# Second cross attention opened on half of its first unit, and doubled context tiles turned whole, in a two-layer decoder on eight cores

## What was changed

It acts in three places. (1) The three `y` jobs of the second sequence turn tiles which GpSimd has copied twice side by side (`ytd`, 125 by 128, kept in the space of W1): four transposes of a 128-column tile in place of eight fp32 products with the identity; they are issued at other slots, and GpSimd's split of the keys, which overwrites that space, waits for them. (2) The second cross attention takes only two blocks of maxima ahead of its loop. The first six slots hold half of the first unit each: two key tiles by 224 columns; the other two blocks' maxima are six reductions of 500 columns in the loop, turned before slot 6. The exponentials of step 2 go to a third buffer, and the values of steps 0 and 1 are issued at slots 9 and 11. (3) The last three `v` jobs are issued earlier, in places that `keep_clock` filled.

```diff
 class Background:
-    BANKS = {"k": (1, 6, 0, 1, 0, 1), "y": (1, 0, 4, 2, 2, 2), "v": (3, 5, 3, 7, 7, 7)}
+    BANKS = {"k": (1, 6, 0, 1, 0, 1), "y": (1, 0, 4, 2, 2, 2), "v": (3, 5, 3, 3, 7, 6)}
...
+            elif i >= NKC:
+                pe.wait_ge(self.y_doubled, 1)
+                for j in range(4):
+                    last = nc.tensor.transpose(ps[:, bank, TT * j:TT * j + TT],
+                                               self.K.ytd[:, 4 * (i - NKC) + j, :, :].rearrange("p a c -> p (a c)"),
+                                               self.K.ident[0:TT, 0:TT])
...
-    def pool_split(self, pool, n_keys):
+    def pool_split(self, pool, n_keys, n_turned):
         nc, K = self.K.nc, self.K
         pool.wait_ge(self.high_done, n_keys)
+        pool.wait_ge(self.mm_done, n_turned)
...
+    def pool_double(self, pool):
+        K = self.K
+        pool.wait_ge(self.y_scaled[1], 1)
+        K.nc.gpsimd.tensor_copy(K.ytd, self.batch(K.ytw, 1).unsqueeze(2).broadcast_to([TT, NTT, 2, CTX_C])
+                                ).then_inc(self.y_doubled, 1)
...
 class CrossAttention:
+        self.groups = len(layer.BLOCKS)
+        self.more = self.groups - UNITS
+        self.early = STEP_T * UNIT_STEPS if self.more else 0
...
+        if n < self.early:
+            half, pair = divmod(n, NTT // 2)
+            if pair == 0:
+                pe.wait_ge(self.row_done, self.row_count(half + 1))
+            self.layer.pe_half_scores(out, half, pair).then_inc(self.sc_done, 1)
+            return
...
                 if at_end:
-                    self.pe_max_rows(pe, w + 1)
+                    self.pe_max_rows(pe, w + self.more + 1)
                 else:
+                    if self.early and STEP_T * st + i == NTT // 2 - 1:
+                        self.pe_max_rows(pe, 1)
                     for n in self.maxima(w, k, i):
                         self.pe_max(pe, n)
...
-                if st >= 1 and (at_end or i == 1 and (k < UNIT_STEPS - 1 or w + 1 == UNITS)):
+                if st < UNIT_STEPS and self.early:
+                    if (k, i) in ((2, 1), (2, 3)):
+                        for half in range(2):
+                            self.pe_values(pe, i // 2, half)
+                elif st >= 1 and (at_end or i == 1 and (k < UNIT_STEPS - 1 or w + 1 == UNITS)):
...
 class StackedLayer:
-    FIRST_BLOCKS = (0, 2, 1, 3)
+    FIRST_BLOCKS = (0, 1)
     BLOCK = BR
-    BLOCKS = [[UC * w + BR * b for b in range(NBLK)] for w in range(UNITS)]
-    MAX_FIRST, MAX_AT = 3, (((1, 1, 1, 1), (1, 1, 1, 1), (1, 1, 1, 1)),) * UNITS
+    BLOCKS = [[0, BR], [2 * BR, 3 * BR]] + [[UC * w + BR * b for b in range(NBLK)] for w in range(1, UNITS)]
+    MAX_FIRST = 2
+    MAX_AT = (((1, 1, 1, 1), (1, 2, 2, 2), (2, 2, 1, 1)), ((1, 1, 1, 1), (1, 2, 1, 1), (1, 2, 1, 1))) + (
+        ((1, 1, 1, 1), (1, 1, 1, 1), (1, 1, 1, 1)),) * 2
...
+    def pe_half_scores(self, out, half, pair):
+        nc, K = self.K.nc, self.K
+        for j in range(2):
+            t = 2 * pair + j
+            last = nc.tensor.matmul(out[:, self.GC * j:self.GC * j + self.GC], K.KS[:, half, TT * t:TT * t + TT],
+                                    K.Q[:, self.GC * half:self.GC * half + self.GC], start=True, stop=True, skip_group_check=True)
+        return last
...
-    xa0 = CrossAttention(K, "xa0", 32 ** -0.5, xl0, bg, ((0, 2, 0), (1, 1, 0), (1, 1, 1)))
+    xa0 = CrossAttention(K, "xa0", 32 ** -0.5, xl0, bg, ((0, 2, 0), (1, 0, 1), (1, 2, 0)))
...
         @block.gpsimd
             xl0.pool_ones(pool, 0)
+            bg.pool_double(pool)
+            pool.wait_ge(bg.y_doubled, 1)
             xl0.pool_ones(pool, 1)
...
         @block.tensor
             xl1.pe_bias(pe)
-            K.keep_clock(1, 5)
+            pe.wait_ge(moe0.acc_done, 6)
+            bg.pe(pe, 1)
             ln_x3.pe(pe)
             K.keep_clock(1, 3)
             xl1.pe_queries(pe)
+            bg.pe(pe, 1)
             K.keep_clock(1, 5)
             xa1.pe_first_max(pe, 0)
+            pe.wait_ge(bg.high_done, len(bg.jobs) - 2)
             xa1.pe_first_max(pe, 1)
+            pe.wait_ge(xl1.qs_done, NB)
             bg.pe(pe, 1)
-            pe.wait_ge(xl1.qs_done, NB)
-            K.keep_clock(xl1.Q_BANK, 4)
-            xa1.pe_first_max(pe, 2)
-            bg.pe(pe, 1)
-            xa1.pe_first_max(pe, 3)
-            K.keep_clock(xl1.Q_BANK, 5)
-            pe.wait_ge(xa1.first_max, 3)
-            bg.pe(pe, 1)
+            pe.wait_ge(bg.high_done, len(bg.jobs) - 1)
+            K.keep_clock(7, 10)
             xa1.pe_max_rows(pe, 0)
```

More of the change, by code:

```diff
@@ L471, in __init__ @@
         self.var_ready, self.rstd_ready = s("bg_var_ready"), s("bg_rstd_ready")
-        self.y_scaled = [s(f"bg_y_scaled_{u}") for u in range(NB)]
+        self.y_scaled, self.y_doubled = [s(f"bg_y_scaled_{u}") for u in range(NB)], s("bg_y_doubled")
         self.split_high, self.split_low = s("bg_split_high"), s("bg_split_low")
@@ L516, in pe @@
                                             start=True, stop=True, skip_group_check=True)
+            elif i >= NKC:
[4 more added lines that the diff above has]
+                                               self.K.ident[0:TT, 0:TT])
             else:
-                pe.wait_ge(self.y_scaled[i // NKC], 1 if i // NKC else i + 1)
+                pe.wait_ge(self.y_scaled[0], i + 1)
                 for j in range(4):
@@ L603, in pool_scale @@
     def pool_scale(self, pool):
+        K = self.K
         pool.wait_ge(self.rstd_ready, 2)
-        self.K.nc.gpsimd.tensor_tensor(self.batch(self.K.ytw, 1), self.batch(self.y, 1), along(self.row(2, 1), CTX_C),
-                                       ALU.mult).then_inc(self.y_scaled[1], 1)
+        K.nc.gpsimd.tensor_tensor(self.batch(K.ytw, 1), self.batch(self.y, 1), along(self.row(2, 1), CTX_C),
+                                  ALU.mult).then_inc(self.y_scaled[1], 1)
+    def pool_double(self, pool):
+        K = self.K
+        pool.wait_ge(self.y_scaled[1], 1)
+        K.nc.gpsimd.tensor_copy(K.ytd, self.batch(K.ytw, 1).unsqueeze(2).broadcast_to([TT, NTT, 2, CTX_C])
+                                ).then_inc(self.y_doubled, 1)
 class CrossAttention:
@@ L661, in max_of @@
     def max_of(self, n):
-        w = next(w for w in range(1, UNITS) if n < self.max_count(w + 1))
+        w = next(w for w in range(1, self.groups) if n < self.max_count(w + 1))
         return w, n - self.max_count(w)
@@ L669, in maxima @@
         done = self.layer.MAX_FIRST + sum(at[:slot])
-        return range(done, min(done + at[slot], self.max_count(UNITS)))
+        return range(done, min(done + at[slot], self.max_count(self.groups)))
     def pe_max(self, pe, n):
@@ L688, in pe_max_rows @@
         if w == 0:
-            pe.wait_ge(self.first_max, NBLK)
+            pe.wait_ge(self.first_max, len(self.layer.BLOCKS[0]))
         else:
@@ L693, in pe_max_rows @@
             pe.wait_ge(self.row_done, self.row_count(w))
-            if w >= 2:
-                pe.wait_ge(self.layer.finished, w - 1)
+            if w - self.more >= 2:
+                pe.wait_ge(self.layer.finished, w - self.more - 1)
         n, rows = len(self.layer.BLOCKS[w]), self.layer.BLOCK
@@ L705, in pe_scores @@
             pe.wait_ge(self.exp_done, n - len(self.SCORE_BANKS) + 1)
+        out = K.ps[0:TT, self.SCORE_BANKS[n % len(self.SCORE_BANKS)], 0:UC]
+        if n < self.early:
[4 more added lines that the diff above has]
+            return
         if t == 0:
-            pe.wait_ge(self.row_done, self.row_count(w + 1))
+            pe.wait_ge(self.row_done, self.row_count(w + self.more + 1))
             for r in self.layer.scores_ready(w):
                 pe.wait_ge(*r)
-        last = self.layer.pe_scores(K.ps[0:TT, self.SCORE_BANKS[n % len(self.SCORE_BANKS)], 0:UC], w, t)
+        last = self.layer.pe_scores(out, w, t)
         last.then_inc(self.sc_done, 1)
@@ L715, in pe_values @@
         w, t = st // UNIT_STEPS, STEP_T * (st % UNIT_STEPS) + 2 * half
-        n = STEP_T * st + 2 * half
-        pe.wait_ge(self.exp_done, n + 2)
+        n = NTT // 2 + 2 * st + half if st < UNIT_STEPS and self.early else STEP_T * st + 2 * half + 1
+        pe.wait_ge(self.exp_done, n + 1)
         if t == 0 and w >= 1:
@@ L723, in pe_values @@
         last = self.layer.pe_values(self.K.ps[:, self.VALUE_BANK, :], w, t,
-                                    self.K.PT[:, st % 2, 2 * half:2 * half + 2, :])
+                                    self.layer.PT[st % len(self.layer.PT)][:, 2 * half:2 * half + 2, :])
         last.then_inc(self.pv_done, 1)
@@ L785, in act @@
                 if (k, i) == (UNIT_STEPS - 1, STEP_T - 1) and w + 1 < UNITS:
-                    self.act_max_rows(act, w + 1)
+                    self.act_max_rows(act, w + self.more + 1)
+                if self.early and n == NTT // 2:
+                    self.act_max_rows(act, 1)
                 act.wait_ge(self.sc_done, n + 1)
[L788 to L792, removed]
```

(41 more changed lines are left out.)

## The program it belongs to

```python
# x: (16, 56, 128) queries; ctx: (16, 1500, 64) context; 16 heads in both cross attentions
x = x + L0_xattn(layernorm(x), ctx)      # self attention, feed forward, then cross attention over ctx, feed forward
x = x + moe(layernorm(x))                # 8 experts, top 2
# the second cross attention
qh = (layernorm(x) @ Wq + bq)            # 16 heads of 8
kh = (ctx @ Wk + bk); vh = (ctx @ Wv + bv)
x = x + softmax(qh @ kh.T / sqrt(8)) @ vh @ Wo + bo
x = x + moe1(layernorm(x))
```

## The kernel as it stood

| | |
|---|---|
| median of 3 runs | 201.96 us (201.66 to 202.14) |
| profiled execution | 202.15 us, span 200.3 us on the slowest core, 199.8 to 200.3 on the eight |
| TensorE clock granted | 1.00 on all cores |
| TensorE, VectorE, ScalarE, GpSimd busy | 94%, 54%, 57%, 27% of the span |
| chain that ended last, by engine | TensorE 72%, VectorE 15%, ScalarE 4%, GpSimd 3% |

### Profiler output for the unedited kernel

The page is one execution under the profiler, slowest core; times in us unless marked ns, Lnnn a source line. Parts: engine busy times, 40 slices in busy tenths (PEclk is TensorE's granted clock), DMA queues, the critical chain, the costliest instruction groups (busy, mean ns, idle before and its releaser), DMA issues.

```text
span 200.3 us, 4243 instructions; the slowest of 8 cores (199.8 to 200.3 us)
## 1 busy us (share of the span) xinstructions
PE 188.3 (94%) x1691; PEld 143.5 (72%) x1691; DVE 108.5 (54%) x241; ACT 113.5 (57%) x278; POOL 53.4 (27%) x57
## 2 busy tenths in 40 slices
PE   8899999889899999999999899989999998989995
PEld 8766667747566665645388899878678786769994
DVE  4369777997465765401053351369888884123421
ACT  2145798246584476555344565432877768852662
POOL 4640655610099991000011300151000000104000
DMA  6999940000000799977980000499200000000000
GB/s 136 261 245 293 355 170 3 2 0 3 0 0 2 153 193 220 204 153 213 340 268 24 0 5 0 139 288 298 119 3 0 3 0 3 2 3 0 3 0 11
DMA packets 3874, 20.61 MB, mean 103 GB/s; under 512 B 577, under 2 KB 1061, under 8 KB 2831
## 3 DMA queue, kind: packets, MB, share of 16 engines
q1 hardware_dynamic: 3855, 20.35, 37.4%
HBM read 15.68 MB, written 0.06 MB: 79 GB/s over the span
## 4 chain that ended last, share of the span: by engine, by line
PE 72%; DVE 15%; ACT 4%; POOL 3%; issue 3%; DMA 2%; DVEq 0%; ACTq 0%
PE ps L1035 10%; PE ps L683 7%; PE ps L1323 7%; PE ps L1314 7%; PE ps L1028 6%; PE ps L1029 5%; PE ps L1237 5%; PE ps L1223 4%; PE ps L116 3%; DVE xa_MX L815 2%; DVE xa_MP L826 2%; PE ps L514 2%; PE ps L521 2%; DMA first_rows<-in_x 2%; PE ps L649 1%
## 5 line engine op out<-in xcount | busy, mean ns | idle before, releaser
L791 ACT ACTIVATE arena<-ps 125x448 f32<-125x448 f32 x96 | 48.0, 543 | 20.9 <-PE ps L1029 12.8
L826 DVE TENSOR_REDUCE xa_MP<-ps 112x1 f32<-112x500 f32 (+1 forms) x66 | 41.1, 674 | 15.1 <-PE ps L683 14.6
L1350 ACT ACTIVATE arena<-ps,consts 128x112 f32<-128x112 f32 x64 | 17.2, 358 | 11.9 <-PE ps L1323 11.9
L184 POOL TENSOR_TENSOR ln_rstd<-ln_var,minus_half 112x1 f32<-112x1 f32 x9 | 5.1, 568 | 59.6 <-DVE ln_var L168 59.6
L1035 PE MATMUL ps<-arena,ytw 125*64 125x448 f32 x96 | 20.6, 551 | 0.0
L116 PE MATMUL ps<-minus_half 128*128 128x128 f32 x132 | 19.8, 299 | 0.9 <-POOL euler L1581 0.9
L116 PEld LDWEIGHTS ps<-minus_half 128*128 128x128 f32 x132 | 18.3, 213 | 1.7 <-POOL euler L1581 0.9
L1223 PE MATMUL ps<-Q,KS 128*125 128x224 f32 x96 | 18.3, 285 | 0.7 <-ACT arena L791 0.4
L1223 PEld LDWEIGHTS ps<-Q,KS 128*125 128x125 f32 x96 | 15.6, 186 | 4.7 <-issue 1.8
L1028 PE MATMUL ps<-Q,YH 128*125 128x448 f32 x48 | 18.9, 394 | 0.0
L1029 PE MATMUL ps<-QM,YLM 128*125 128x448 f32 x48 | 17.5, 365 | 0.0
(11 more groups left out here) (173 smaller groups left out, 292.9 us busy)
## 6 DMA issues: line engine op xcount, KB each, us to landing
W<-in_w SPq DMA_DIRECT2D x4, 2048.0 KB
KS<-W SPq DMA_DIRECT2D x12, 375.0 KB, 6.8
arena<-in_a SPq DMA_DIRECT2D x2, 512.0 KB, 11.1
arena<-in_a SPq DMA_DIRECT2D x1, 1024.0 KB, 6.4
arena<-in_a SPq DMA_DIRECT2D x3, 256.0 KB, 7.6
V<-in_fold SPq DMA_DIRECT2D x1, 768.0 KB, 14.3
arena<-in_ctxT SPq DMA_DIRECT2D x1, 750.0 KB, 10.0
arena<-in_ctx SPq DMA_DIRECT2D x1, 672.0 KB
```

Of the source, the lines that this page charges most:

```text
L791: nc.scalar.activation(K.PT[:, st % 2, i, :], K.ps[0:TT, self.SCORE_BANKS[n % len(self.SCORE_BANKS)], 0:UC], ACT.Exp, scale=self.scale).th ...
L826: nc.vector.tensor_reduce(K.xa_MP[rows, i:i + 1], K.ps[rows, self.MAX_BANKS[n % len(self.MAX_BANKS)], 0:KC], axis=AX.X, op=ALU.max).then_i ...
```

## Measured

The kernel needs nearly the same time, 0.43% less.

The changed kernel takes 201.23 us (median of 5, 201.06 to 201.31) against 201.97 us in the same comparison: ratio 0.9957, 95% interval 0.9943 to 0.9971. It is 0.74 us faster, where 1.96 us was forecast.

The account below looks back on a forecast made before the run. TensorE was taken to bound the first cross attention's chain and VectorE the second's maxima: 201.96 - 2.4 + 0.5 = 200.0 us, range 198.8 to 201.3 us.

Parts of the forecast that it names:

- The turning jobs: First cross attention, TensorE's chain: three shorter jobs save 1.7 us, a vanished wait brings it to 2.4 us.
- the price of a job: First cross attention: a new job is four transposes of at most 0.11 us, 0.44 us against 1.00 us before.
- I expect that wait to vanish: First cross attention: the 0.74 us idle before the third job, sharing the second's bank, goes as a values step lies between.
- The start of the second attention's loop: Second cross attention: scores and exponentials start 4 us earlier, but VectorE reduces the same maxima; second unit's rows 0.3 us earlier.
- The charge for the second unit: Second cross attention: only the needed 18 maxima issued, VectorE idles through 0.91 us of value products, 14 maxima remain; 0.8 us charged.
- the step before it: Second cross attention, up to the second unit's rows: VectorE nearly always busy, rows near 148.4 us, 0.3 us earlier.
- The strongest counter-case: Second cross attention: VectorE starves at each value step of the first two units, loses 3 us, 202.6 us; slower 0.06.
- Two terms: The sum's 2.4 us gained in the first cross attention and net 0.5 us lost in the second.

## Looking back

### Why the prediction was right in its direction and wrong in its size

The main cause of the outcome: the transposes in the first cross attention gain 2.0 us, and the new opening of the second one gives 1.25 us back, 1.10 us of it in its second unit: VectorE idles 1.66 us there (0.29 us with the old opening), since no maximum is queued while TensorE turns the second unit's rows and multiplies the next 32 value products. The first attention's part alone took 199.98 us; the whole change takes 201.23 us; the whole change with two maxima issued earlier takes 199.95 us, which wins 0.75 us in the second unit and 0.44 us ahead of it.

**The turning jobs.** The prediction said that three jobs save 0.56 us each, 1.7 us in all, and that an idle stretch of 0.74 us in front of the third goes too, 2.4 us. The direction and the path were right, and the price of a job was too (0.44 forecast, 0.43 measured for two of the three; the second took 0.62 us behind 0.33 us of idle time). From the first job to the next turning of rows the chain took 10.77 us before and 8.70 us after, 2.07 us less; the time fell by 2.02 us with this part alone. The step that failed here is "I expect that wait to vanish". It left the third job and turned up before the second: all three jobs write one bank, and 0.33 us of the 0.74 us remained until VectorE had read the first job's result. So the idle time gave 0.41 us, not 0.74 us; the jobs took 1.48 us for 3.07 us, 1.59 us less where 1.7 us was forecast.

A term that the prediction did not have made the idle time worth even less. With the jobs moved apart in their old form, the idle stretch fell from 0.74 to 0.14 us and the kernel took 201.92 us against 202.00 us, within its interval the same. The first full-width product behind work that is 64 columns wide took 0.40 instead of 0.20 us, a restart, and jobs standing apart have more such changes: four for two, which with 0.16 us more for the values ate 0.56 us of the 0.60 us. The transposes are full width, and behind them the next product took 0.20 us. No run changed the width alone, so that the width is the cause is read from the traces and not shown by an experiment. It matches a key property that the Trainium skill's "TensorEngine Tiling (Array Packing)" states under Tiling Modes, Key Properties: changing the tiling mode drains TensorE. The 0.20 us is this trace's number. The Trainium skill's "TensorE: Matmul & The Clock Gate" says in its Terms that the transpose mode of this chip is 4 times faster for FP32. By the trace a doubled tile took 0.25 us as products (1.00 us for four tiles, four passes each) and 0.11 us turned, one pass: 2.3 times faster, and it is this number that the sum needs.

**The start of the second attention's loop.** The prediction put the first narrow maximum 3.9 us earlier than before relative to the stage's start. It was 3.73 us (that maximum came 5.87 us earlier, the stage's first wide one 2.14 us). It also said that this buys nearly nothing, since the same maxima have to be reduced, and forecast the second unit's rows 0.3 us earlier. They came 0.18 us later (their maxima were merged 15.60 against 15.42 us from the first wide reduction), 0.5 us off, the larger of the two misses in this stage. The last maximum needed was issued behind 32 value products, and VectorE idled 0.35 us for it, as in the kernel before; with two maxima issued earlier that gap is gone and the merge came at 15.16 us, 0.26 us earlier than before, as forecast. That VectorE bounds this stretch is so, but only just: with 2.1 us of its work taken away the kernel took 200.53 us, 0.70 us less than with the change. In that run ScalarE's six exponentials, 2.75 us, and the turned rows behind them set the pace of the first half.

**The charge for the second unit. With the step before it, this is the term that failed most: 0.5 us forecast, 1.28 us measured.** The prediction saw the mechanism: "only the needed 18 have been issued by then, where before two more were queued; VectorE now idles". It charged 0.8 us and, with the 0.3 us above, a net 0.5 us for the second attention. Measured, the second unit alone took 1.12 us longer (from the merge of its own maxima to that of the third unit's, counted from the first wide reduction: 26.01 - 15.60 = 10.41 us against 24.71 - 15.42 = 9.29 us), 0.3 us more than charged, and the stage 1.28 us longer. VectorE stood idle for 1.66 us at a place where before it did two reductions, 1.26 us, and idled 0.29 us. With two maxima issued earlier, at the same number of reductions, the second unit took 24.82 - 15.16 = 9.66 us, 0.75 us less, and the kernel was 1.28 us faster; 0.37 us of the second unit's 1.12 us remained. The strongest counter-case, that VectorE starves at each value step, loses 3 us and makes the kernel slower, had this same mechanism with too large a price.

**The sum.** 201.96 - 2.4 + 0.5 = 200.0 us should have been 201.97 - 2.02 + 1.28 = 201.23 us. Two terms were each off toward too fast, by 0.4 and 0.8 us, and a small net gain suffers most from that: the time lay in the range, the gain was 0.74 us for 1.96 us.

**What half a unit of early start is worth here.** With the queue mended, the whole change (199.95 us) and the first attention's part alone (199.98 us) can't be told apart. So the early scores, the earlier value jobs and the third buffer of exponentials together add nothing that these runs show. The early start wins 0.28 us up to the merge of the second unit's maxima (15.16 against 15.44 us) and the second unit takes 0.35 us more (9.66 against 9.31 us). The three parts were not run apart, so that the value jobs give nothing by themselves is not shown.

### What to carry to other kernels

When an issue order is rewritten, count for each engine what stands queued at the moment its feeder turns to something long: a feeder that has issued exactly what the next wait needs leaves its consumer idle for the whole of the long piece. Here that was one place, 1.66 us of idle time, and two maxima issued earlier took 1.28 us off the kernel. A stage that starts earlier is worth only what its slowest engine gains; here the start moved by 3.7 us and the first result that others wait for came 0.18 us later as issued, 0.26 us earlier with the queue mended. And idle time on a trace is no gain until one has looked at what the instructions around it will cost in the new order.

### What the runs showed of the hardware

- A full-width product right behind work 64 columns wide took 0.40 us instead of 0.20 us in TensorE's chain; behind four fp32 transposes of 128 columns it took 0.20 us. In the kernel before, the load of its weights began at 48.66 us, behind products 64 columns wide that end at 48.72 us by the profile; in the changed one at 47.81 us, behind transposes that end at 48.08 us: 0.27 us ahead in place of 0.06 us.
- An fp32 product with the identity ran as two passes of about 0.06 us each (16 passes in 1.00 us); an fp32 transpose of a 125 by 128 tile was one pass of 0.11 us (four in 0.43 us).
- Narrow maxima of 500 columns follow each other every 0.59 us on VectorE (11 in 6.53 us), one of 1500 columns every 1.65 us (4 in 6.60 us): three narrow ones cost 0.1 us more than a wide one.
